# A recommendation tower on one core: xa copied into PSUM, single PSUM outputs, a fourth split pair of tiles with one rest on GpSimd

### Which function is being tuned?

```python
e = jnp.stack([tbl_f[ids[:, f]] for f in range(32)], axis=1)     # 512 x 32 x 64
def cin(h, h0, W, b):                                            # o: 128 outputs
    x = jnp.einsum('bhd,bmd,ohm->bod', h, h0, W.reshape(128, Hn, 32)) + b[None, :, None]
    return relu(x)
x1 = cin(e, e, W1, b1)
direct2 = cin(x1[:, :64], e, W2, b2)
z = sum over d of concat([x1[:, 64:], direct2], axis=1)          # 512 x 192
h = concat([z, dense_ctx], axis=1)
y = relu(relu(h @ W_top1 + b_top1) @ W_top2 + b_top2) @ W_top3   # 512 x 1
```

### What does the change do?

`xa` stays in SBUF as the DMA's target, and ScalarE copies each half of it into PSUM (`xa_ps`, four banks); layer 2's products read it there. The outputs `x1_ps` and `x2_ps` have one buffer each: layer 1 of a unit waits for the drain of the unit before, and so does layer 2, and the drain of layer 2 goes in one piece. Tile 4 joins tile 5 in a split group; the rest of tile 4 is formed on VectorE and that of tile 5 on GpSimd, and tile 5's products with its rest are multiplied behind tile 9 (`MULT_ORDER`). GpSimd's gathers are spread so that they alternate with these rests. The head's parts move behind the last layer 2.

```diff
@@ -29,9 +29,13 @@
 PAIRS2 = T2 // 2
 RING = 8
 
-SPLIT = ((2, 3), (5,), (10, 11), (12, 13))
+SPLIT = ((2, 3), (4, 5), (10, 11), (12, 13))
 RESTS = (2, 3, 6, 7)
 GRING = 2
+POOLED = 5
+POOL_K, POOL_N = 1, 1
+MULT_ORDER = (0, 1, 2, 3, 4, 6, 7, 8, 9, 5, 10, 11, 12, 13, 14, 15)
+AHEAD = 6
 WHOLE = tuple(q for q in range(T2) if not any(q in group for group in SPLIT))
 ORDER2 = WHOLE + tuple(q for group in SPLIT for q in group)
 NW = len(WHOLE)
@@ -112,11 +116,12 @@
         t2 = late[:, 2].rearrange("p (n b) -> p n b", b=B)
         y_sb = x1[0:1, 0:B]
 
-        x1_ps = pb("x1_ps", [P, 2, N])
-        x2_ps = pb("x2_ps", [P, 2, N])
-        head_ps = x1_ps[:].rearrange("p a (n b) -> p (a n) b", b=B)
-        top2_ps = x2_ps[:, U % 2].rearrange("p (n b) -> p n b", b=B)
-        y_ps = x2_ps[0:1, (U - 1) % 2, 0:B]
+        x1_ps = pb("x1_ps", [P, N])
+        x2_ps = pb("x2_ps", [P, N])
+        xa_ps = pb("xa_ps", [P, A_ARR, N])
+        head_ps = xa_ps[:].rearrange("p a (n b) -> p (a n) b", b=B)
+        top2_ps = x1_ps[:].rearrange("p (n b) -> p n b", b=B)
+        y_ps = x2_ps[0:1, 0:B]
 
         s_ids, s_idx = sem("s_ids"), sem("s_idx")
         s_gather = [sem(f"s_gather{g}") for g in range(GBS)]
@@ -130,6 +135,8 @@
         s_w1_ready, s_w2_part, s_w2_rest = sem("s_w1_ready"), sem("s_w2_part"), sem("s_w2_rest")
         s_pair1, s_far, s_pair2 = sem("s_pair1"), sem("s_far"), sem("s_pair2")
         s_part_x, s_split_x, s_part, s_rest = sem("s_part_x"), sem("s_split_x"), sem("s_part"), sem("s_rest")
+        s_rest_pool = sem("s_rest_pool")
+        s_xa_ps = [sem(f"s_xa_ps{i}") for i in range(A_ARR)]
         s_mult1, s_mult2 = sem("s_mult1"), sem("s_mult2")
         s_x1, s_x2 = sem("s_x1"), sem("s_x2")
         s_top1, s_t1, s_top2, s_t2 = sem("s_top1"), sem("s_t1"), sem("s_top2"), sem("s_t2")
@@ -142,10 +149,17 @@
             return unit * len(MULT1) + MULT1.index(tile) + 1
 
         def mult2(unit, q):
-            return unit * T2 + q + 1
+            return unit * T2 + MULT_ORDER.index(q) + 1
+
+        def feat_free(unit, q):
+            n = unit * T2 + q - RING
+            return mult2(n // T2, n % T2) if n >= 0 else 0
 
         def pair2(unit, p):
             return unit * PAIRS2 + p + 1
+
+        def half2(unit, i):
+            return pair2(unit, ((i + 1) * B_ARR - 1) // 2)
 
         def group(unit, k):
             return unit * len(SPLIT) + k + 1
@@ -174,12 +188,22 @@
             pool.wait_ge(s_ids, 32)
             nc.gpsimd.tensor_tensor(idx[:], ids_sb[:], offs_sb[:].to_broadcast([P, U * NG]), ALU.add).then_inc(s_idx, 1)
             pool.wait_ge(s_idx, 1)
+            def form_rest(u):
+                pool.wait_ge(s_part, group(u, POOL_K))
+                nc.gpsimd.tensor_tensor(rest[:, POOL_K % GRING, POOL_N, :], feat2[:, POOLED % RING, :],
+                                        part[:, POOL_K % GRING, POOL_N, :].bitcast(F32), ALU.subtract).then_inc(s_rest_pool, 1)
+
             gather(0)
             gather(1)
-            for u in range(2, U):
+            for u in range(2, AHEAD):
                 gather(u)
                 store(u - 1)
-            store(U - 1)
+            for u in range(U):
+                if u + AHEAD < U:
+                    gather(u + AHEAD)
+                if u + AHEAD <= U:
+                    store(u + AHEAD - 1)
+                form_rest(u)
 
         @block.sync
         def _(sp):
@@ -201,7 +225,7 @@
 
             def load_xa(u, i):
                 if u >= 1:
-                    sp.wait_ge(s_pair2, pair2(u - 1, ((i + 1) * B_ARR - 1) // 2))
+                    sp.wait_ge(s_xa_ps[i], u)
                 src = x1[i:i + (HG - 1) * HSTEP + 1:HSTEP]
                 sp.dma_start(xa[:, i, :], src.unsqueeze(1).to_broadcast([HG, Q, N])).then_inc(s_xa[i], 16)
 
@@ -299,7 +323,8 @@
                 split_far(u)
 
             def form_rest(u, k):
-                q, n = SPLIT[k][0], len(SPLIT[k])
+                q = SPLIT[k][0]
+                n = len(SPLIT[k]) - (k == POOL_K)
                 slot = q % RING
                 dve.wait_ge(s_part, group(u, k))
                 nc.vector.tensor_tensor(rest[:, k % GRING, 0:n, :], feat2[:, slot:slot + n, :],
@@ -310,15 +335,15 @@
                     q = 2 * p
                     i, j = divmod(q, B_ARR)
                     if j == 0:
-                        dve.wait_ge(s_xa[i], (u + 1) * 16)
+                        dve.wait_ge(s_xa_ps[i], u + 1)
                     if i == 0 and j >= T1:
                         rolled(u, j)
                         rolled(u, j + 1)
-                    past = u * T2 + q + 2 - RING
+                    past = max(feat_free(u, q), feat_free(u, q + 1))
                     if past > 0:
                         dve.wait_ge(s_mult2, past)
                     slot = q % RING
-                    nc.vector.tensor_tensor(feat2[:, slot:slot + 2, :], xa[:, i, :].unsqueeze(1).to_broadcast([P, 2, N]),
+                    nc.vector.tensor_tensor(feat2[:, slot:slot + 2, :], xa_ps[:, i].unsqueeze(1).to_broadcast([P, 2, N]),
                                             roll[:, u % BS, j:j + 2, :], ALU.mult).then_inc(s_pair2, 1)
                     for k, after in enumerate(RESTS):
                         if after == p:
@@ -361,6 +386,12 @@
                     act.wait_ge(s_mult2, mult2(u - 1, SPLIT[k - GRING][-1]))
                 nc.scalar.activation(part[:, k % GRING, 0:n, :], feat2[:, slot:slot + n, :], ACT.Copy).then_inc(s_part, 1)
 
+            def copy_xa(u, i):
+                act.wait_ge(s_xa[i], (u + 1) * 16)
+                if u >= 1:
+                    act.wait_ge(s_pair2, half2(u - 1, i))
+                nc.scalar.activation(xa_ps[:, i], xa[:, i], ACT.Copy).then_inc(s_xa_ps[i], 1)
+
             def drain1(u, samples):
                 act.wait_ge(s_mult1, (u + 1) * len(MULT1))
                 if u >= 1:
@@ -368,7 +399,7 @@
                         act.wait_ge(s_xa[i], u * 16)
                 for b in samples:
                     cols = slice(b * D, (b + 1) * D)
-                    last = nc.scalar.activation(x1[:, cols], x1_ps[:, u % 2, cols], ACT.Relu, bias=b1_sb[:],
+                    last = nc.scalar.activation(x1[:, cols], x1_ps[:, cols], ACT.Relu, bias=b1_sb[:],
                                                 accum_out=z1[:, u * UB + b:u * UB + b + 1])
                 if UB - 1 in samples:
                     last.then_inc(s_x1, 1)
@@ -377,7 +408,7 @@
                 act.wait_ge(s_mult2, (u + 1) * T2)
                 for b in samples:
                     cols = slice(b * D, (b + 1) * D)
-                    last = nc.scalar.activation(x2_ps[:, u % 2, cols], x2_ps[:, u % 2, cols], ACT.Relu, bias=b2_sb[:],
+                    last = nc.scalar.activation(x2_ps[:, cols], x2_ps[:, cols], ACT.Relu, bias=b2_sb[:],
                                                 accum_out=z2[:, u * UB + b:u * UB + b + 1])
                 if UB - 1 in samples:
                     last.then_inc(s_x2, 1)
@@ -396,32 +427,30 @@
                     nc.scalar.activation(t2[:, n, cols], top2_ps[:, n, cols], ACT.Relu,
                                          bias=bt2_sb[:, n:n + 1]).then_inc(s_t2, 1)
 
-            first, second = range(UB // 2), range(UB // 2, UB)
             act.wait_ge(s_bias, 32)
             round_far(0)
             drain1(0, range(UB))
+            copy_xa(0, 0)
             for t in range(U - 1):
                 round_far(t + 1)
                 if t >= 1:
-                    drain2(t - 1, first)
+                    drain2(t - 1, range(UB))
+                copy_xa(t, 1)
                 round_part(t, 0)
                 round_part(t, 1)
-                if t >= 1:
-                    drain2(t - 1, second)
                 drain1(t + 1, range(UB))
                 round_part(t, 2)
+                copy_xa(t + 1, 0)
                 round_part(t, 3)
             act.wait_ge(s_head, 16 * HEAD_LOADS)
-            drain2(U - 2, first)
-            round_part(U - 1, 0)
-            round_part(U - 1, 1)
-            drain2(U - 2, second)
-            round_part(U - 1, 2)
-            round_part(U - 1, 3)
+            drain2(U - 2, range(UB))
+            copy_xa(U - 1, 1)
+            for k in range(len(SPLIT)):
+                round_part(U - 1, k)
+            drain2(U - 1, range(UB))
             relu_top1(0)
-            drain2(U - 1, range(UB))
+            relu_top1(1)
             relu_top2(0)
-            relu_top1(1)
             relu_top2(1)
 
         @block.tensor
@@ -440,9 +469,9 @@
                 return last
 
             def layer1(u):
-                ps = x1_ps[:, u % 2]
-                if u >= 2:
-                    pe.wait_ge(s_x1, u - 1)
+                ps = x1_ps
+                if u >= 1:
+                    pe.wait_ge(s_x1, u)
                 for n, tile in enumerate(MULT1):
                     start, stop = n == 0, n == len(MULT1) - 1
                     if tile == FAR:
@@ -453,10 +482,14 @@
```

(31 more changed lines are left out.)

### What did one profiled run look like?

The page is one execution under the profiler, slowest core; times in us unless marked ns, Lnnn a source line. Parts: engine busy times, 40 slices in busy tenths (PEclk is TensorE's granted clock), DMA queues, the critical chain, the costliest instruction groups (busy, mean ns, idle before and its releaser), DMA issues.

```text
span 1106.8 us, 10379 instructions
## 1 busy us (share of the span) xinstructions
PE 1071.3 (97%) x3144; PEld 584.0 (53%) x3144; DVE 1004.0 (91%) x519; ACT 549.6 (50%) x2221; POOL 288.2 (26%) x195
## 2 busy tenths in 40 slices
PE   1699999999999999999999999999999999999999
PEld 0255555555555555555555554555555555555555
DVE  2599999899999999999999999999999999999972
ACT  0245564445565544456454456554455645445634
POOL 7888888888870000000000000000000000000000
PEclk9899999999999999999999999999999999999999
DMA  6975555776565566644456654446664445665200
GB/s 214 343 270 196 201 220 214 267 259 227 205 210 193 199 228 228 217 163 162 163 209 228 229 190 153 168 173 228 228 218 162 159 164 209 228 228 182 105 20 1
DMA packets 70539, 217.48 MB, mean 197 GB/s; under 512 B 11905, under 2 KB 12417, under 8 KB 70354
## 3 DMA queue, kind: packets, MB, share of 16 engines
q1 hardware_dynamic: 63410, 204.48, 51.6%
q0 software_dynamic: 7072, 12.33, 3.6%
HBM read 174.82 MB, written 8.39 MB: 166 GB/s over the span
## 4 chain that ended last, share of the span: by engine, by line
PE 94%; DVE 2%; DMA 2%; issue 1%; ACT 0%; POOL 0%; SPq 0%; DVEq 0%
PE x_ps L431 91%; DVE feat L321 1%; PE x_ps L438 1%; DMA xa<-x 1%; PE x_ps L490 1%; DVE rest L305 1%; DMA roll<-rows 1%; ACT x L371 0%; PE x_ps L481 0%; PE x_ps L480 0%; POOL gathered L164 0%; DMA gathered<-in_table,idx 0%; DVE feat L280 0%; DMA offs_sb<-in_offs 0%; DMA rows<-gathered 0%
## 5 line engine op out<-in xcount | busy, mean ns | idle before, releaser
L431 PE MATMUL x_ps<-feat,w_sb 128*128 128x512 f32 x1664 | 743.4, 597 | 31.5 <-DVE feat L280 29.4
L321 DVE TENSOR_TENSOR feat<-xa,roll 128x2048 f32<-128x2048 f32 x256 | 578.2, 2285 | 34.4 <-PE x_ps L431 30.5
L431 PEld LDWEIGHTS x_ps<-feat,w_sb 128*128 128x128 f32 x1664 | 314.7, 191 | 387.1 <-issue 368.5
L362 ACT ACTIVATE part<-feat 128x2048 fp32r<-128x2048 f32 (+1 forms) x128 | 217.2, 1698 | 174.0 <-DVE feat L321 174.0
L305 DVE TENSOR_TENSOR rest<-feat,part 128x2048 fp32r<-128x2048 f32 (+1 forms) x128 | 258.1, 2017 | 4.7 <-ACT part L362 4.7
L164 POOL DMA_INDIRECT gathered<-in_table,idx x128 | 252.3, 1971 | 38.9 <-issue 38.7
L380 ACT ACTIVATE x_ps<-x_ps,b_sb 128x64 f32<-128x64 f32 x512 | 148.1, 296 | 117.4 <-PE x_ps L431 117.4
L431 PE MATMUL x_ps<-part,w_part 128*128 128x512 f32 x448 | 178.8, 480 | 0.4 <-ACT part L362 0.4
L280 DVE TENSOR_TENSOR feat<-same,roll 128x2048 f32<-128x2048 f32 x64 | 146.3, 2285 | 33.7 <-DMA roll<-rows 33.7
L371 ACT ACTIVATE x<-x_ps,b_sb 128x64 f32<-128x64 f32 x512 | 152.9, 395 | 7.2 <-PE x_ps L431 7.2
L371 ACT ACTIVATION_READ_ACCUMULATOR x<-x_ps,b_sb 128x1 f32 x512 | 142.8, 290 | 0.0
(11 more groups left out here) (24 smaller groups left out, 59.9 us busy)
## 6 DMA issues: line engine op xcount, KB each, us to landing
roll<-rows SPq DMA_DIRECT2D x256, 512.0 KB, 6.6
xa<-x SPq DMA_DIRECT2D x64, 512.0 KB, 3.4
same<-rows SPq DMA_DIRECT2D x32, 512.0 KB, 4.2
x_sides<-rows SPq DMA_DIRECT2D x128, 128.0 KB, 5.6
rows<-gathered POOLq DMA_DIRECT2D x62, 128.0 KB, 5.6
gathered<-in_table,idx POOLq DMA_INDIRECT x128, 5.7
w_sb<-in_w SPq DMA_DIRECT2D x1, 1024.0 KB, 5.1
same<-in_wt1z SPq DMA_DIRECT2D x2, 256.0 KB, 3.1
```

The costliest lines, as they stand in the source:

```text
L321: nc.vector.tensor_tensor(feat2[:, slot:slot + 2, :], xa[:, i, :].unsqueeze(1).to_broadcast([P, 2, N]), roll[:, u % BS, j:j + 2, :], ALU.m ...
L362: nc.scalar.activation(part[:, k % GRING, 0:n, :], feat2[:, slot:slot + n, :], ACT.Copy).then_inc(s_part, 1)
L431: last = nc.tensor.matmul(ps[:, c * BANK:(c + 1) * BANK], w, x[:, c * BANK:(c + 1) * BANK], start=start, stop=stop)
```

### What were the times without the change?

| what | value |
|---|---|
| median of 3 runs | 1110.41 us |
| the profiled execution | 1108.58 us, span 1106.8 us |
| TensorE (PE) busy | 1071.3 us, 97% |
| VectorE (DVE) busy | 1004.0 us, 91% |
| ScalarE (ACT) busy | 549.6 us, 50% |
| GpSimd (POOL) busy | 288.2 us, 26% |
| mean granted TensorE clock | 0.996 |
| chain that ended last | PE 94%, DVE 2%, DMA 2%, issue 1% |

### What was expected?

The prediction took TensorE, 97% busy, to bound the kernel before. It summed 1110 us, 137 us for the per-unit waits and 3 us for the head to 1250 us, range 1215 to 1278.

### Did it help?

The kernel now needs 13.9% more time.

| | before | after |
|---|---|---|
| median | 1110.46 us | 1264.92 us (1263.96 to 1266.14, 4 runs) |
| ratio to before, 95% interval | | 1.1393 [1.1373, 1.1413] |
| span of the profiled execution | 1106.8 us | 1264.3 us |
| mean granted TensorE clock | 0.996 | 0.958 |

What follows compares the result with a forecast made beforehand.

Steps and rivals of the forecast that it cites:

- The price per unit: TensorE waits in each unit for the late rest of tiles 12 and 13: about 4.3 us more, 137 us over 32 units.
- 6.6 us later: Delay of VectorE's seventh pair: tile 5 ends 7.0 us later behind tiles 6 to 9, less 0.34 us.
- 2.4 us of slack: Behind VectorE's seventh pair: the rest of tiles 12 and 13 ended at 595.41 and was wanted at 597.83.
- 0.19 us from tile 5's last matmul to the pair: Before the change, VectorE's seventh pair starts 0.19 us after tile 5's last matmul, at 586.51.
- The product with xa in PSUM: On VectorE, taken at the 2.2 us of one from SBUF; 0.1 us either way is 6 us in all.
- The forecast's strongest case for the other side: VectorE's products and rests twice as fast, chain 8.8 to 4.4 us, 11 us saved: 1100 us; chance of faster 0.03.
- The drain in one piece, the copy, GpSimd's rest: New waits should fit: drain 4.7 us under layer 1's 7.4 us, copy 1.1 us, GpSimd's rest some 10 us early.
- the split of tile 4: On TensorE, splitting tile 4 saves 0.34 us in each of 32 units, 11 us in all.
- 3 us in the forecast: At the kernel's end, the head behind the last unit adds about 3 us.
- the clock as a risk: TensorE's waits could lower its clock; this widens the range upward, with no term in the sum.

### Why was the prediction right, and where it was too low?

The forecast was 1250 us with a range of 1215 to 1278; measured were 1264.92 us, 154.5 us more than before, ratio 1.1393 [1.1373, 1.1413].

The main cause: in the changed kernel tile 5's products with its rest (what rounding the tile to fp32r left) are multiplied behind tiles 6 to 9, and VectorE's seventh pair of products, which writes into the ring slots of tiles 4 and 5, waits until TensorE is done with both. It waits 5.7 us in every unit (181.8 us in all), and its two rests come too late for TensorE. With tile 5's products back in their natural place and nothing else undone the kernel took 1110.83 us, the time of before (ratio 1.0004). With the late place alone put into the kernel before it took 1264.06 us (ratio 1.1375), as slow as with the whole change.

**The price per unit: right, with one wait too few.** The forecast had VectorE's seventh pair 6.6 us later and 2.4 us of slack behind it, and took 4.3 us more per unit. Counted from the unit's far product the pair starts 6.56 us later (18.33 against 11.77 us), and most units take 36.99 against 32.72 us, 4.27 us more. The forecast's own terms give 6.6 - 2.4 = 4.2 us, so that its 4.3 us lies nearer to the measured 4.27 is luck. It had TensorE wait once in a unit, for the rest of tiles 12 and 13. The trace has it wait already for the rest of tiles 10 and 11, 2.72 us, and then, where the clock stayed at 1.00, 1.33 us more for that of tiles 12 and 13. The second rest ends last, so the length of the unit is still set by the rest that the forecast named. (Its 0.19 us from tile 5's last matmul to the pair runs from 586.32, where the matmuls behind that one start; nothing hangs on it.) That the slack is a fixed amount shows in the kernel with tile 5 behind tile 7, where the delay is two whole tiles shorter: the unit fell by 3.42 us, to 33.57 us, and the kernel to 1146.90 us. With the late place alone in the kernel before, where tile 4 is not split and the delay is the full 7.0 us, most units took 37.32 us, 4.60 us more, and 7.0 less 2.4 is 4.6. That it is the slots shows in the kernel that keeps the late order but lets the pair start once the rests of tiles 4 and 5 are formed: 1111.10 us. Its place on TensorE costs nothing there.

**The product with xa in PSUM: right.** It was taken at the rate of one from SBUF; the mean is 2281 ns against 2285 ns. The Trainium skill, "VectorE: DVE Perf Modes", section "The perf-mode tier table (the rule you actually need)", has float32 `tensor_tensor` at the single rate from SBUF as from PSUM; by that table too the copy gives a product no speed, and the trace agrees. The forecast's strongest case for the other side, products and rests at twice the speed, did not come.

**The drain in one piece, the copy, GpSimd's rest: right inside a unit.** The forecast held that none of them would be waited for. Sixteen samples drained in 4.7 us, the copy of half of `xa` took 1.06 us, and GpSimd's rest 2.6 us, done 10 us ahead of its matmuls. The first and last sample of the drain, with the copy behind them, and then GpSimd's rest:

```profile
611.16 0.29 ACT L411 ACTIVATE x_ps<-x_ps,b_sb 128x64 f32<-128x64 f32 x1 [1.25 <-PE x_ps L460]
...
615.53 0.37 ACT L411 ACTIVATE x_ps<-x_ps,b_sb 128x64 f32<-128x64 f32 x1
...
615.82 1.11 ACT L393 ACTIVATE xa_ps<-xa 128x1024 f32<-128x1024 f32 x1
```

```profile
583.75 2.60 POOL L193 TENSOR_TENSOR rest<-feat,part 128x1024 fp32r<-128x1024 f32 x1 [27.49 <-ACT part L387]
```

With the late place undone and all of this kept, a unit takes 32.42 us, 0.30 us less than before, nearly the 0.34 us that the forecast had for the split of tile 4.

**What was mis-sized: the start, the end and the clock, 3 us in the forecast.** The sum was 15 us too low. The spans of the two profiled executions differ by 157.5 us, 3 us more than the medians, and fall into 32 x 4.27 = 136.6 us of the main cause, which the forecast had at 137, and three terms of 7.4, 8.2 and 5.4 us, for which it had 3 us in all. First, the clock: behind the pause of 2.7 us TensorE's granted clock stays at 1.00 in some units, falls to 0.50 (1.2 of 2.4 GHz) for some 3 us in others, and for between 6 and 7 us in the six long ones. Two of these stretches, window by window (start:end us, us, PE busy with instructions, granted clock, DMA share, GB/s), first of a unit of 36.99 us, then of one of 38.20 us:

```profile
600.00:602.00 2.00, 0.00 (x0) 0.96 1.01 385
602.00:604.00 2.00, 1.90 (x5) 0.50 1.04 418
604.00:606.00 2.00, 2.00 (x8) 0.69 1.00 369
606.00:608.00 2.00, 2.00 (x9) 1.00 0.99 377
```

```profile
264.00:266.00 2.00, 1.48 (x4) 0.50 1.02 397
266.00:268.00 2.00, 2.00 (x6) 0.50 0.96 356
268.00:270.00 2.00, 2.00 (x6) 0.50 0.89 272
270.00:272.00 2.00, 2.00 (x7) 0.81 0.65 254
```

In the first the slow matmuls end before the next rest is there, so the clock costs nothing; in the second they run on past it, and the unit takes 1.2 us more. Six such units are 7.0 us of the 131.2 us that the 29 units in the middle take more; small differences of the other units are the last 0.4 us. The forecast had named the clock as a risk and put nothing into the sum. The Trainium skill, "TensorE: Matmul & The Clock Gate", section "Part 1: The HAM clock gate (the "warmup" mystery)", says that the throttled state is the default and that activity releases it; the trace agrees in that the clock falls only behind a pause and comes back while TensorE works.

Second, the end: behind the last unit's far product the kernel takes 16.7 us more than before (90.6 against 74.0 us). The layer 2 of two units lies in it, so 8.5 us (2 x 4.27) are the main cause's, and about 8.2 us are the end's own. The last unit has no layer 1 ahead of its layer 2 to cover the drain of the one output buffer, and TensorE stands still. After:

```profile
1211.70 5.93 PE L460 MATMUL x_ps<-feat,w_sb 128*128 128x512 f32 x8 [5.00 <-ACT x_ps L411]
```

The eight matmuls behind this wait take 5.4 us, from 1211.70 to 1217.07, at a granted clock of 0.50 in most of it; before, the same eight took 3.0 us. The layer 2 ahead of it also has the long stretch of low clock, which costs 1.2 us in a unit. The forecast had put its 3 us here, for the head that moved behind the last unit, and that is not where the time goes: the head took 6.4 us between the last two units and 14.8 us at the end before, some 21 us in all, and takes 20.8 us at the end after. The step that failed is the drain: the forecast let layer 1 cover it and did not ask what covers it in the last unit.

Third, the start: ScalarE's first copy of `xa` waits for its DMA (12.9 us) and stands ahead of the rounding for the second unit's far product, which TensorE then waits for:

```profile
54.27 0.79 PE L467 MATMUL x_ps<-split_x,w1x_split 64*128 64x512 f32 x2 [5.00 <-DVE split_x L291]
```

Before, that product ran at 46.67 us. The third unit's far product comes 9.7 us later, of which one unit's 4.3 us are the main cause's and about 5.4 us the start's. With tile 5 in its natural place both stay: that far product 5.7 us later than before, and the end 6.8 us longer. Together they more than eat the 8.8 us that the middle saves (940.1 against 948.9 us for the 29 units), and so that kernel is no faster than the one before. With the late place alone in the kernel before, the end is longer by 9.2 us only, two units at 4.60 us: the end's own term belongs to the rest of the change. That it is the single output's drain at the end, and the copy of `xa` at the start, is read from the waits in the traces; no run undid them one by one.

### What carries over to other kernels?

In a ring of buffers the last reader's place in its engine's order is a release time: before moving work back in one engine's queue, look for who waits for its buffer, how much slack lies behind that wait, and price the move as delay less slack, times the units. Where the later reader reads a copy (here `part` and `rest`) and not the slot itself, the slot can be freed when the copy is made. Work that fits inside a repeating unit can still cost at both ends of the kernel, where the work that covered it is missing.

### What did the runs show of the hardware?

A float32 product of 128 x 2048 on VectorE took 2281 ns with one operand in PSUM and 2285 ns with both in SBUF. A rest of 128 x 1024 took 2.6 us on GpSimd and 1.2 us on VectorE. Not expected was that the same pause costs differently. Behind the same 2.7 us of waiting for a rest, TensorE's granted clock stayed at 1.00 in one unit after,

```profile
227.52 1.21 PE L460 MATMUL x_ps<-rest,w_part 128*128 128x512 f32 x4 [2.72 <-DVE rest L330]
```

was at 0.50 for some 3 us in the one shown at 602.10 (2.08 us for the same four matmuls), and for between 6 and 7 us in six units. In the kernel with tile 5 behind tile 7, whose pause is 0.89 us, the mean clock was 0.993. What decides between the three cases was not tried.
